# Six-layer attention block: float32r steps and transposes as 64-row pairs, and one ring of eight PSUM banks

**Profiler page.** One profiled execution on the slowest core, in us unless ns is written; L12 is line 12 of the kernel. 1 busy time (PEld: TensorE's weight loads), 2 busy tenths in 40 slices (PEclk: granted clock), 3 DMA queues, 4 the chain that ended last, 5 costly groups with the idle time before them and its releaser, 6 DMA issues.

```text
span 2487.9 us, 63230 instructions
## 1 busy us (share of the span) xinstructions
PE 2393.9 (96%) x24352; PEld 1855.5 (75%) x24352; DVE 1926.6 (77%) x4308; ACT 1454.0 (58%) x2321; POOL 1104.9 (44%) x1606
## 2 busy tenths in 40 slices
PE   5999999999999989999999999999999999999997
PEld 4766767688888868878776666667777778888886
DVE  6888988877778877777788888878789876666662
ACT  1444444565555544455556677677677777666664
POOL 1333434444444433455445677786445443222220
PEclk8999999999999999999999999999999999999998
DMA  5453343222111111232222322222422221111120
GB/s 168 107 157 89 98 102 81 94 75 67 63 63 63 63 43 48 76 106 87 89 92 94 98 92 83 72 82 91 136 93 99 99 76 63 63 63 63 59 84 13
DMA packets 138379, 208.55 MB, mean 84 GB/s; under 512 B 43857, under 2 KB 52321, under 8 KB 138082
## 3 DMA queue, kind: packets, MB, share of 16 engines
q1 hardware_dynamic: 113506, 201.03, 24.7%
q0 software_dynamic: 24576, 3.49, 1.1%
HBM read 40.70 MB, written 4.19 MB: 18 GB/s over the span
## 4 chain that ended last, share of the span: by engine, by line
PE 68%; DVE 9%; issue 2%; ACT 1%; POOL 1%; DMA 0%; DVEq 0%; ACTq 0%
PE ps_pv L854 9%; PE ps_st L677 8%; PE ps_nat L659 7%; PE ps_misc L770 5%; PE ps_misc L886 3%; DVE mx L1307 3%; PE ps_misc L809 3%; PE ps_misc L919 3%; PE ps_misc L954 2%; PE ps_misc L903 2%; PE ps_misc L865 2%; PE ps_misc L955 2%; PE ps_misc L956 2%; PE ps_misc L921 2%; PE ps_misc L920 2%
## 5 line engine op out<-in xcount | busy, mean ns | idle before, releaser
L1037 ACT ACTIVATE pt<-ps_st 128x1024 f32<-128x1024 f32 (+1 forms) x768 | 760.3, 990 | 656.2 <-PE ps_st L677 367.4
L1428 POOL DMA_DIRECT2D q_st<-shifts_t x768 | 456.4, 599 | 1062.7 <-DVE shifts_t L1319 1062.2
L1307 DVE TENSOR_REDUCE mx<-ps_nat 128x4 f32<-128x1024 f32 x560 | 679.8, 1214 | 185.0 <-PE ps_nat L659 166.6
L659 PE MATMUL ps_nat<-k_st,q_st 64*128 64x256 f32 (+1 forms) x3072 | 353.8, 308 | 36.2 <-DVE mx L1307 20.1
L677 PE MATMUL ps_st<-q_st,k_st 64*128 64x256 f32 (+1 forms) x3072 | 366.5, 317 | 10.0 <-ACT pt L1037 6.2
L854 PE MATMUL ps_pv<-pt,vaug 128*32 128x256 f32 (+1 forms) x6144 | 374.5, 376 | 0.0
L677 PEld LDWEIGHTS ps_st<-q_st,k_st 64*128 64x128 f32 x3072 | 231.5, 185 | 145.2 <-issue 106.3
L659 PEld LDWEIGHTS ps_nat<-k_st,q_st 64*128 64x128 f32 x3072 | 233.4, 186 | 111.3 <-issue 63.9
L854 PEld LDWEIGHTS ps_pv<-pt,vaug 128*32 128x32 f32 x6144 | 171.8, 110 | 124.2 <-ACT pt L1037 7.1
L1086 ACT ACTIVATE hT<-ps_misc,cols 128x256 f32<-128x256 f32 x288 | 121.3, 477 | 130.3 <-PE ps_misc L921 72.4
L919 PE MATMUL ps_misc<-xF_hi,up_hi 128*128 128x256 f32 x512 | 158.1, 309 | 14.1 <-DVE qk L1185 10.9
(11 more groups left out here) (159 smaller groups left out, 5061.5 us busy)
## 6 DMA issues: line engine op xcount, KB each, us to landing
q_st<-qk SPq DMA_DIRECT2D x576, 128.0 KB
k_st<-qk SPq DMA_DIRECT2D x576, 128.0 KB, 2.1
q_st<-shifts_t POOLq DMA_DIRECT2D x768, 4.0 KB, 1.8
weights<-in_weights SPq DMA_DIRECT2D x19, 512.0 KB, 4.0
cT<-in_ctx_t SPq DMA_DIRECT2D x32, 256.0 KB, 2.8
cn<-in_ctx SPq DMA_DIRECT2D x32, 256.0 KB, 2.7
xT<-in_x_t SPq DMA_DIRECT2D x16, 256.0 KB, 3.2
xn<-in_x SPq DMA_DIRECT2D x16, 256.0 KB, 3.0
```

Of the source, the lines that this page charges most:

```text
L659: return nc.tensor.matmul(ps_nat[:, j, hf, 0:keys], lhs, rhs, start=hf == 0, stop=last)
L1037: nc.scalar.activation(pt[:, g % PT_SLOTS, :, 0:used], ps_st[:].rearrange("p j a b -> p j (a b)")[:, :, 0:used], ACT.Exp, scale=SCALE).the ...
L1307: last = nc.vector.reduce_max(out, ps_nat[:], AX)
L1428: nc.gpsimd.dma_start(rows[:, b], shifts_t[32 * b:32 * b + 32, i, :]).then_inc(split_in[rot][i], 16)
```

**Old kernel.**

| what | value |
|---|---|
| time, median of 3 runs | 2486.88 us (2486.25 to 2492.78) |
| profiled execution | 2489.72 us, span 2487.9 us |
| granted TensorE clock | 0.991 |
| TensorE busy | 2393.9 us, 96% of the span |
| TensorE weight loads | 1855.5 us (75%) |
| VectorE busy | 1926.6 us (77%) |
| ScalarE busy | 1454.0 us (58%) |
| GpSimd busy | 1104.9 us (44%) |

**Task.**

```python
q = (Q @ in_proj_w[:E].T + in_proj_b[:E]).reshape(B, S, H, d)
k = (K @ in_proj_w[E:2 * E].T + in_proj_b[E:2 * E]).reshape(B, S, H, d)
v = (V @ in_proj_w[2 * E:].T + in_proj_b[2 * E:]).reshape(B, S, H, d)
scores = jnp.einsum('bqhd,bkhd->bhqk', q, k) / jnp.sqrt(jnp.asarray(d, q.dtype))
attn = jax.nn.softmax(scores, axis=-1)
ctx = jnp.einsum('bhqk,bkhd->bqhd', attn, v).reshape(B, S, E)
attn_out = ctx @ out_proj_w.T + out_proj_b
x = _layernorm(Q + attn_out, ln1_w, ln1_b)
ff = jnp.tanh(x @ w1.T + b1) @ w2.T + b2
return _layernorm(x + ff, ln2_w, ln2_b)
```

**Change tried.**

`WIDE` names the kinds of steps and the attentions in which a step takes two neighbouring banks. Such a projection (all float32r ones) is made of pairs of 64-row matmuls: rows 0 to 63 accumulate one half of the output in one bank while rows 64 to 127 accumulate the other half in the other bank, and a second phase swaps them, after waiting for the first phase (`rows_done`) where the step is cut in halves. A `WIDE` transpose of 128x128 becomes two of 64 rows and 64 columns. The transposes of `otr` and all fp32 projections stay on the full array. The eight banks are one ring in which each step takes the banks that were used longest ago, so that `nat`, `st` and `pvg` no longer have banks of their own. All entries of `STEPS` have new times, and readers take their new layouts with rearranged access patterns; for `otr` VectorE's division is one instruction for each half.

```diff
-MISC = 3
+BANKS = 8
+WIDE = {"nat": range(NA), "st": range(NA), "pq": (2, 4), "pk": (2, 4), "pvv": (2, 4),
+        "ff1": (1, 5), "ff2": (1, 5), "ff2a": (1, 5),
+        "xtr": (1, 2, 3, 4, 5), "xff": (1, 3, 5), "ctr": (3, 5), "ott": (1, 4, 5), "pvt": (0,)}
...
-                bank = next(b for b in turn if b not in held.values())
-                turn.remove(bank)
-                turn.append(bank)
-                uses[bank] += 1
-                self.bank[e] = bank, uses[bank]
+                taken = {b for banks in held.values() for b in banks}
+                age = {b: k for k, b in enumerate(turn) if b not in taken}
+                if wide(e):
+                    first = min((b for b in age if b + 1 in age), key=lambda b: (max(age[b], age[b + 1]), b))
+                    banks = [first, first + 1]
+                else:
+                    banks = [min(age, key=age.get)]
+                turn = [b for b in turn if b not in banks] + banks
+                self.before[e] = sorted({last[b] for b in banks if last[b]})
...
-        ps_nat = ctx.enter_context(nc.psum_tensor("ps_nat", [P, 2, 2, S], F32))
-        ps_st = ctx.enter_context(nc.psum_tensor("ps_st", [P, 2, 2, S], F32))
-        ps_pv = ctx.enter_context(nc.psum_tensor("ps_pv", [P, 2, S], F32))
-        ps_misc = ctx.enter_context(nc.psum_tensor("ps_misc", [P, MISC, 512], F32))
+        ps = ctx.enter_context(nc.psum_tensor("ps", [P, BANKS, 512], F32))
...
                 def open_bank(e, part=None):
 
-                    bank, count = win.bank[e]
-                    if count > 1 and part != 1:
-                        pe.wait_ge(misc_out[bank], count - 1)
-                    return ps_misc[:, bank, :]
+                    if part == 1 and wide(e):
+                        pe.wait_ge(rows_done, phases[e])
+                    if part != 1:
+                        for old in win.before[e]:
+                            if old[0] == "nat":
+                                pe.wait_ge(max_done, nth(old))
+                            elif old[0] == "st":
+                                pe.wait_ge(exp_done, nth(old))
+                            else:
+                                wait_out(pe, old)
+                    return ps[:, win.bank[e][0], :]
+
+                def both_turns(e, c, src):
+
+                    if not wide(e):
+                        return nc.tensor.transpose(ps[:, win.banks[e][0], P * c:P * c + P], src, ident[:])
+                    for g in range(2):
+                        rows = slice(GROUP * g, GROUP * g + GROUP)
+                        last = nc.tensor.transpose(ps[:, win.banks[e][g], GROUP * c:GROUP * c + GROUP], src[rows], ident[rows, rows])
+                    return last
+
+                def both_rows(e, swap, lhs, rhs, start, stop):
+
+                    out = halves_of(e)
+                    if not wide(e):
+                        return nc.tensor.matmul(out[:, swap, :], lhs[swap], rhs[swap], start=start, stop=stop)
+                    for g in range(2):
+                        half, rows = g ^ swap, slice(GROUP * g, GROUP * g + GROUP)
+                        last = nc.tensor.matmul(out[:, half, :], lhs[half][rows], rhs[half][rows], start=start and not swap,
+                                                stop=stop and bool(swap))
+                    return last
...
-                            for c in halves:
-                                out, cut = bank[:, c * S:(c + 1) * S], slice((2 * i + c) * P, (2 * i + c + 1) * P)
-                                for dk in range(2):
-                                    nc.tensor.matmul(out, up_hi[dk][:, cut], xF_hi[:, dk, :], start=dk == 0, stop=False)
-                                    nc.tensor.matmul(out, lo[:, dk, cut], xF_hi[:, dk, :], start=False, stop=False)
-                                    last = nc.tensor.matmul(out, up_hi[dk][:, cut], xF_lo[:, dk, :], start=False, stop=dk == 1)
+                            cuts = [slice((2 * i + c) * P, (2 * i + c + 1) * P) for c in range(2)]
+                            for dk in range(2):
+                                w_hi, w_lo = [up_hi[dk][:, cut] for cut in cuts], [lo[:, dk, cut] for cut in cuts]
+                                both_rows(e, part, w_hi, [xF_hi[:, dk, :]] * 2, dk == 0, False)
+                                both_rows(e, part, w_lo, [xF_hi[:, dk, :]] * 2, False, False)
+                                last = both_rows(e, part, w_hi, [xF_lo[:, dk, :]] * 2, False, dk == 1)
```

More of the change, by code:

```diff
@@ L230, in __init__ @@
         halved = {e for e, *_ in self.by["q"]}
-        self.kinds, self.bank = {}, {}
+        self.kinds, self.bank, self.banks, self.before, self.ready = {}, {}, {}, {}, {}
         for e in self.order:
             self.kinds.setdefault(e[0], []).append(e)
-        uses, held = [0] * MISC, {}
-        turn = list(range(MISC))
-        freeing = [s for s in self.by["d"] if s[0][0] in RELEASE and not (s[0][0] == "xfl" and attention(s[0][1]) == 5)]
+        uses, fills, held, last = [0] * BANKS, [0] * BANKS, {}, [None] * BANKS
+        turn = list(range(BANKS))
+        freeing = [s for s in self.by["a"] + self.by["d"]
+                   if s[0][0] in RELEASE and not (s[0][0] == "xfl" and attention(s[0][1]) == 5)]
         for e, part, *_ in sorted(self.by["p"] + self.by["q"] + freeing, key=lambda s: s[2:]):
@@ L239, in __init__ @@
             if kind in RELEASE:
-                del held[RELEASE[kind], n, 0]
-            if kind not in MISC_KINDS or (kind == "ott" and attention(n) == 0):
+                del held[RELEASE[kind], n, i]
+            if kind not in IN_BANKS or (kind == "ott" and attention(n) == 0):
                 continue
@@ L248, in __init__ @@
             if kind in ("ff2a", "ff2") and attention(n) != 3 and tail in held:
-                self.bank[e] = held[tail], uses[held[tail]]
-            else:
-                bank = next(b for b in turn if b not in held.values())
-                turn.remove(bank)
-                turn.append(bank)
-                uses[bank] += 1
-                self.bank[e] = bank, uses[bank]
+                self.banks[e] = held[tail]
+                self.bank[e], self.ready[e] = ((held[tail][0], n[held[tail][0]]) for n in (uses, fills))
+            else:
+                taken = {b for banks in held.values() for b in banks}
[7 more added lines that the diff above has]
+                self.before[e] = sorted({last[b] for b in banks if last[b]})
+                uses[banks[0]] += kind not in ("nat", "st")
+                fills[banks[0]] += kind not in ("nat", "st", "pvg")
+                self.bank[e], self.banks[e] = (banks[0], uses[banks[0]]), banks
+                self.ready[e] = banks[0], fills[banks[0]]
+                for b in banks:
+                    last[b] = e
                 if kind == "ff2a":
-                    held[tail] = bank
+                    held[tail] = banks
                 elif self.keeps(e) or e in halved:
-                    held[e] = bank
+                    held[e] = banks
             if kind == "ff2" and attention(n) != 3:
@@ L270, in keeps @@
         kind, a = e[0], attention(e[1])
-        return (kind == "e0" or kind in ("pq", "pk") or kind == "xtr" and a in SPLIT_X
+        return (kind in ("pvg", "e0", "pq", "pk") or kind == "xtr" and a in SPLIT_X
                 or kind == "xff" and a == 1)
@@ L398, in block_kernel @@
         cln_var, cln_rstd, cln_hat = sem("cln_var"), sem("cln_rstd"), sem("cln_hat")
-        misc_ready = [sem(f"misc_ready{b}") for b in range(MISC)]
-        misc_out = [sem(f"misc_out{b}") for b in range(MISC)]
+        bank_full = [sem(f"bank_full{b}") for b in range(BANKS)]
+        bank_out = [sem(f"bank_out{b}") for b in range(BANKS)]
         q_in = [[sem(f"q_in{r}{h}") for h in range(2)] for r in range(2)]
@@ L459, in wait_out, with halves_of, scores_of, scaled_out @@
                 bank, count = win.bank[e]
-                eng.wait_ge(misc_out[bank], count)
+                eng.wait_ge(bank_out[bank], count)
+        def halves_of(e):
+            banks = win.banks[e]
+            if len(banks) == 2:
+                return ps[:, banks[0]:banks[0] + 2, 0:S]
+            return ps[:, banks[0], :].rearrange("p (f d) -> p f d", f=2)
+        def scores_of(e):
+            first = win.banks[e][0]
+            return ps[:, first:first + 2, :].rearrange("p j (h s) -> p j h s", h=2)
+        def scaled_out(e):
+            return e[0] == "otr" and attention(e[1]) in (2, 3)
+        def turned_in(e):
+            first = win.banks[e][0]
+            if not wide(e):
+                return ps[:, first, :].rearrange("p (c g r) -> p c g r", g=2, r=GROUP)
+            return ps[:, first:first + 2, 0:S].rearrange("p g (c r) -> p c g r", r=GROUP)
+        def blocks_of(dst):
+            return dst.rearrange("p a (h g r) -> p (a h) g r", g=2, r=GROUP)
         def wait_filled(eng, e):
             if e in win.bank:
-                bank, count = win.bank[e]
```

(169 more changed lines are left out.)

148 lines of the change are left out of this document (75 added, 73 removed), and 114 rows, old and new, of the table STEPS.

**Outcome.** The edit saved 0.91% of the run time.

The changed kernel takes 2464.56 us (median of 4 runs, 2462.06 to 2471.0) against 2486.57 us before: a ratio of 0.9909, 95% interval 0.989 to 0.9927. It is 22 us faster, where about 105 us were forecast, and 2.6 us outside the forecast range.

What follows compares the result with a forecast made beforehand. The prediction took TensorE, busy 2393.9 of 2487.9 us, as the bound. Fewer tiling changes (65), paired transposes (40) and the ring (15), less 15 given back, made 105 us saved: 2382 us, between 2310 and 2462.

Steps and rivals of the forecast that it cites:

- A change between full-array and 64-row work costs 0.2 us: On TensorE, each change of tiling was taken to cost about 0.09 + 0.10 = 0.2 us beside streaming.
- The number of changes: On TensorE, about 1000 stretches of 64-row work would fall to 760 to 900, saving 40 to 96 us, say 65.
- Float32r pairs stream at the rate of the full array: In TensorE's float32r steps, full-array matmuls run at 0.118 us each; two pairs of a 64-row step would need 0.24.
- Paired transposes: In 240 TensorE steps, pairs would take near 0.30 us instead of 0.43, saving 31 to 51 us, say 40.
- The ring: One ring of banks lets scores run ahead of readers; of 36.2 and 10.0 us idle before them, perhaps 15 go.
- 15 us back: Loss from steps needing two neighbouring banks, second halves waiting for the first to drain, and more VectorE instructions: 15 us.

**Why the prediction was wrong.**

The forecast was 2382 us (2310 to 2462) against 2486.57 before; the kernel took 2464.56, 83 us more than forecast. The direction and the mechanism of the gain were right; the sum failed in the term for what the change gives back (steps on two banks, second halves that wait for the first, more VectorE instructions), put at 15 us without a count or a price. The traces show 59 us at the second halves and 60 us of other waits in its place.

The main cause, shown: a paired float32r step has two halves that swap PSUM banks, and the second waits until the first's last result is in PSUM. In 151 of the steps the halves stand one behind the other, and there each second half costs 0.34 us (`ff1`) or 0.43 us (`pq`, `pk`) over its streaming, 58.9 us in the trace of the changed kernel. With that wait taken away, and each second half sent to the banks of the first so that it needs none, the same number and shapes of instructions in the same order took 2397.55 us: 67 us less, and 16 us above the forecast.

Point by point:

- A change between full-array and 64-row work costs 0.2 us: right. With the float32r steps back on the full array the order had 458 more changes, and these cost 92 us in the trace. (The Trainium skill, "TensorEngine Tiling (Array Packing)", Key Properties, says that changing the tiling mode drains TensorE. The trace fits: behind two score pairs the next step's first load starts 0.09 us late, and its first matmul takes 0.10 us more than 0.118.)
- The number of changes: the prediction took 1000 stretches of 64-row work before, from how much longer than 276 ns the scores were, and 760 to 900 after, as if steps were mixed at random, and made 40 to 96 us of it. Both counts were wrong. The two orders have 770 and 551 stretches (1647 and 1182 changes of all kinds). Of the 224 us by which the scores are longer only about 150 lie behind a change; the prediction took all. The difference, 219 stretches and about 90 us, still came out inside the forecast, in part by luck. Counting the changes in the given order would have served better.
- Float32r pairs stream at the rate of the full array: right, 0.706 us for a half in both.
- Paired transposes save 0.13 to 0.21 us in each of 240 steps, say 40 us: right as work, 0.19 us and 46 us in all. But putting them back on the full array made the kernel only 29 us slower, though its trace shows 46 us more work and 46 us more changes: 68 us of waits went at the same time. Work saved in these steps is largely not on the path. That TensorE was 96% busy did not say that every microsecond of it is worth a microsecond: its order is fixed, and a step that comes earlier finds its data or bank not ready.
- The ring would let the scores run ahead of their readers, 15 us of their idle time: not seen in sum. The idle time before `nat` fell from 36.2 to 17.4 us, and that before `st` rose from 10.0 to 32.2, of which 20.8 is the wait for the DMA of the row maxima (3.6 before). With the new order and ring alone, the float32r steps and transposes on the full array as before, the kernel took 2524.06 us, 38 us more than before. The ring itself was not measured apart from the new order.
- "15 us back" for two-bank steps, second halves and VectorE: the step that failed. Measured, 59 us at second halves right behind their first and 60 us of other waits; VectorE was not slower (busy 1891.6 us, 1926.6 before). The prediction named the drain, and could have priced it: 151 neighbouring halves can be counted in the new times, and a full-array matmul that lasts 0.28 us at a spacing of 0.118 says that a wait for one's own last result costs at least the difference, 0.16 us each or 24 us in all.

What stays open: which part of the 60 us of other waits is due to shared banks and which to data that come later. Some 17 us are data, the row maxima for `st`. That saved work turns into such waits fits the kernel with its transposes back on the full array, where they were 68 us less. With one step moved between neighbouring halves the local cost, 0.34 to 0.43 us, fell to at most 0.19, yet the kernel gained only about 13 us (ratio to before 0.9857 instead of 0.9909), and waits elsewhere rose by some 30 us. At least 12 of these are waits for shared banks (`nat` for ScalarE 4.5 to 11.5 us, float32r steps for the row maxima 0.7 to 5.4); the rest was not isolated.

**What to carry to other kernels.**

Where one engine's fixed order is the limit, list the transitions of the order before and after a change (tiling changed, a step waiting for its own predecessor), price each kind from the timeline by the distance of starts, and count them; here two counts, 465 changes fewer and 151 neighbouring halves, give most of the result. A split that halves a step for the sake of its tiling brings a dependency of the engine on itself: put something between the halves when the order is made, and not afterwards. A saving in busy time of the busiest engine is an upper bound, and putting one part of the change back tells how much of it is real.

**What the runs showed of the hardware that had not been expected.**

- TensorE waiting for its own last result costs 0.34 to 0.43 us in a stream of matmuls 0.118 us apart: 0.23 us until the next start, over the normal distance, and 0.10 us or more for a first matmul whose weight load starts together with it (both at 2103.17 in the rows above). With 0.24 us of other pairs between, 0.06 to 0.19 us are left; with 0.7 us between, nothing.
- The profile's view of waits shows 6.2 us of that, in 40 of 151 places, because a matmul's length includes its way to PSUM; without the wait the kernel was 67 us faster.
- Eight 64-row, 64-column fp32 transposes in four pairs take 0.244 us, and four of 128x128 0.436 us. The lengths of such steps differ in the same way; this timeline row of the changed kernel, of eight, stands against 0.60 us for a row of four full ones before:
```profile
58.23 0.41 PE L678 MATMUL ps<-ident,vT 64*128 64x64 f32 x8
```
